# Attention a: flags looked at between a head's masked products and its maxima, biases added by GpSimd from broadcast tiles

### Which function is being tuned?

```python
def _L0_attn_a_ref(x, W_qkv, b_qkv, W_out, b_out):      # x: layer norm of (32, 256, 128)
    qkv = x @ W_qkv.T + b_qkv                           # 384 outputs, all biased
    q, k, v = ...                                       # (32, 16, 256, 8) each
    scores = jnp.einsum('bhid,bhjd->bhij', q, k) * 128 ** -0.5
    topk_scores, indices = jax.lax.top_k(scores, 76)
    attn = softmax(scores with all but the 76 largest of a row at -inf)
    out = jnp.einsum('bhij,bhjd->bhid', attn, v).reshape(32, 256, 128)
    return out @ W_out.T + b_out
x = x + _L0_attn_a_ref(_layernorm(x), ...)
```

### What does the change do?

The bias rows `bv`, `bo` and `bq` become tiles of 128 equal rows, filled by broadcasting transfers. The one-row products leave TensorE. GpSimd adds `bq` to `qtok` in each odd step, and in each even step it adds `bv` while it moves v into `vaug` (a plain copy before) and `bo` to the residual rows of the sequence, after their layer norm was taken. VectorE's `take_mom` waits for the first of these, and its add of the projected output for the last. VectorE's look at the flags moves from between the score copies of head 4 and the masked products of head 3 to just behind those products.

```diff
         ident = sb("ident", [P, P])
-        ones1 = sb("ones1", [1, P])
         wqsT = sb("wqsT", [P, CH, P])
         wksT = sb("wksT", [P, 2, P])
         bqs = sb("bqs", [P, 2, 2])
         minusrow = sb("minusrow", [P, 1])
         wvT = sb("wvT", [P, D])
-        bv = sb("bv", [1, D])
+        bv = sb("bv", [P, D])
         woT = sb("woT", [P, D])
-        bo = sb("bo", [1, D])
+        bo = sb("bo", [P, D])
         wqT = sb("wqT", [P, D])
         wqT_a = sb("wqT_a", [P, D])
...
                 sp.dma_start(pnat[:, :, :], pos.rearrange("(k p) d -> p k d", p=P)).then_inc(s_w, 16)
-                sp.dma_start(bv[:, :], b_qkv[2 * D:3 * D].rearrange("(a n) -> a n", a=1)).then_inc(s_w, 16)
-                sp.dma_start(bo[:, :], b_out.rearrange("(a n) -> a n", a=1)).then_inc(s_w, 16)
+                sp.dma_start(bv[:, :], b_qkv[2 * D:3 * D].rearrange("(a n) -> a n", a=1).to_broadcast([P, D])).then_inc(s_w, 16)
+                sp.dma_start(bo[:, :], b_out.rearrange("(a n) -> a n", a=1).to_broadcast([P, D])).then_inc(s_w, 16)
                 sp.dma_start(gbias[:, :], gate_bias.rearrange("(a n) -> a n", a=1).to_broadcast([P, NE])).then_inc(s_w, 16)
                 for e in range(2):
...
-        bq = ab("bq", [1, D])
+        bq = ab("bq", [P, D])
...
+                def biased_rows(n):
+
+                    wait(pool, s["m0c"], n + 1)
+                    pool.sem_inc(s["pgate"], 1)
+                    pool.tensor_tensor(qtok[:, :, :], qtok[:, :, :], bq[:, :].unsqueeze(1).to_broadcast([P, HALVES, D]), ALU.add).then_inc(s["qrows"], 1)
+
                 front(0)
+                pool.wait_ge(s["inid"], 32)
+                biased_rows(5)
                 guess(0, 0)
                 own.end()
...
                     outsiders(3, (6, 7))
                     if runs(t):
                         move(0, "u1", nt0[:, par, 8 * (u % 2):8 * (u % 2) + 8, :].rearrange("p h i -> p (h i)"), nt[:, 0, :])
+                    if not even and ahead:
+                        biased_rows(m0_before(bb, "qtok"))
                     if runs(t, 2):
                         wait(pool, s["okay"], t - 1)
                     outsiders(2, (0, 1))
...
                         wait(pool, s["m0c"], m0_before(bb - 1, "v") + 1)
                         wait(pool, s["pv"], 4 * (t - 2))
                         pool.sem_inc(s["pgate"], 1)
-                        pool.tensor_copy(vaug4[:, par, :, :, 0:HD].rearrange("p t h d -> p (t h) d"), vraw[:, :, :]).then_inc(s["vput"], 1)
+                        pool.tensor_tensor(vaug4[:, par, :, :, 0:HD],
+                                           vraw[:, :, :].rearrange("p (t h) d -> p t h d", t=HALVES),
+                                           bv[:, :].rearrange("p (h d) -> p h d", d=HD).unsqueeze(1).to_broadcast([P, HALVES, H, HD]),
+                                           ALU.add).then_inc(s["vput"], 1)
+                        wait(pool, s["xn"], bb + 1)
+                        pool.sem_inc(s["pgate"], 1)
+                        rows = xrow2(bb)
+                        pool.tensor_tensor(rows, rows, bo[:, :].unsqueeze(1).to_broadcast([P, HALVES, D]), ALU.add).then_inc(s["biased"], 1)
                     if u == 3:
                         own.end()
...
                 sp.dma_start(bnat[:, :], b_qkv[0:D].rearrange("(n a) -> n a", a=1), allow_slow_non_contiguous=True).then_inc(s["inid"], 16)
-                sp.dma_start(bq[:, :], b_qkv[0:D].rearrange("(a n) -> a n", a=1)).then_inc(s["inid"], 16)
+                sp.dma_start(bq[:, :], b_qkv[0:D].rearrange("(a n) -> a n", a=1).to_broadcast([P, D])).then_inc(s["inid"], 16)
...
                 def values(n):
                     use0(n)
                     for h in range(HALVES):
-                        nc.tensor.matmul(M0[:, h * P:(h + 1) * P], xT[:, h * P:(h + 1) * P], wvT[:, :], start=True, stop=False)
-                        last = nc.tensor.matmul(M0[:, h * P:(h + 1) * P], ones1[:, :], bv[:, :], start=False, stop=True)
+                        last = nc.tensor.matmul(M0[:, h * P:(h + 1) * P], xT[:, h * P:(h + 1) * P], wvT[:, :], start=True, stop=True)
                     last.then_inc(s["m0"], 1)
...
                 def q_rows(n):
                     use0(n)
                     for h in range(HALVES):
-                        nc.tensor.matmul(M0[:, h * P:(h + 1) * P], xT[:, h * P:(h + 1) * P], wqT_a[:, :], start=True, stop=False)
-                        last = nc.tensor.matmul(M0[:, h * P:(h + 1) * P], ones1[:, :], bq[:, :], start=False, stop=True)
+                        last = nc.tensor.matmul(M0[:, h * P:(h + 1) * P], xT[:, h * P:(h + 1) * P], wqT_a[:, :], start=True, stop=True)
                     last.then_inc(s["m0"], 1)
...
                         for i in range(HALVES):
-                            nc.tensor.matmul(M1[:, i * P:(i + 1) * P], oT[:, i * P:(i + 1) * P], woT[:, :], start=True, stop=False)
-                            last = nc.tensor.matmul(M1[:, i * P:(i + 1) * P], ones1[:, :], bo[:, :], start=False, stop=True)
+                            last = nc.tensor.matmul(M1[:, i * P:(i + 1) * P], oT[:, i * P:(i + 1) * P], woT[:, :], start=True, stop=True)
                         last.then_inc(s["m1"], 1)
...
-                def take_mom(b, n, q):
+                def take_mom(b, n):
                     wait(dve, s["m0"], n + 1)
                     dve.sem_inc(s["gate"], 1)
-                    wait(dve, s["m0c"], q)
+                    wait(dve, s["qrows"], b + 1)
                     V.tensor_tensor(prod[:, :, :].rearrange("p n d -> p (n d)"), M0[:, 0:T], qtok[:, :, :].rearrange("p i d -> p (i d)"),
...
                 take_g(1)
-                take_mom(0, 6, 6)
+                take_mom(0, 6)
...
                         if not runs(t, lag):
+                            next(between, None)
                             return
...
+                    def checked():
+                        if runs(t, 2):
+                            check_flags()
+                        yield
+
                     def check_flags():
                         n1 = m1_before(bb, "f0" if even else "f1")
                         wait(dve, s["m1c"], n1 + 1)
...
                             dve.sem_inc(s["gate"], 1)
                         if h == 2 and runs(t, 4):
                             normalise()
-                        if h == 4 and runs(t, 2):
-                            check_flags()
                         if front and not even:
                             if h == 1:
                                 take_g(m1_before(bb, "gram"))
                             if h == 5:
-                                take_mom(bb + 1, m0_before(bb, "mom"), m0_before(bb, "qtok") + 1)
+                                take_mom(bb + 1, m0_before(bb, "mom"))
                         if h == 7 and not even and tail:
                             wait(dve, s["m1"], m1_before(bb, "y") + 1)
+                            dve.sem_inc(s["gate"], 1)
+                            wait(dve, s["biased"], bb - 1)
                             for i in range(HALVES):
                                 n = V.tensor_tensor(xrow(bb - 2, i), xrow(bb - 2, i), M1[:, i * P:(i + 1) * P], ALU.add)
                             n.then_inc(s["m1c"], 1)
                         if h >= 1:
-                            largest(1, h - 1, chosen if h <= 2 else iter(()))
+                            largest(1, h - 1, chosen if h <= 2 else checked() if h == 4 else iter(()))
                         if h == 2:
                             for _ in chosen:
                                 pass

```

More of the change, by code:

```diff
@@ L198, in _ @@
                 pool.affine_select(out=mask_h16[:, :], in_=mask_h16[:, :], compare_op=ALU.is_ge, fill=0.0, base=0,
-                                   pattern=[[-HD, H]], channel_multiplier=1)
-                pool.memset(ones1[:, :], 1.0).then_inc(s_ones, 1)
+                                   pattern=[[-HD, H]], channel_multiplier=1).then_inc(s_ones, 1)
                 pool.wait_ge(s_ones, 2)
@@ L360, in build @@
         s = sems("a", "mv rstd xn m0 m0c m1 m1c var sig scores evac signs u0 u1 u2 thr failed flag okay "
-                      "copied turned spgate out pused pt pv on own aown pown slow oc gate pgate upper vput ini inid")
+                      "copied turned biased qrows spgate out pused pt pv on own aown pown slow oc gate pgate upper vput ini inid")
         max_rows = nc.dram_tensor("max_rows", (P, GT), f32, kind="Internal").ap()
@@ L483, in move, with xrow2 @@
                         pool.wait_ge(s[done], t + 1)
+                    def xrow2(b):
+                        if isinstance(b, int):
+                            return xres[:, b * HALVES:(b + 1) * HALVES, :]
+                        return xres[:, bass.ds(b * HALVES, HALVES), :]
                     def outsiders(lag, heads):
```

### What did one profiled run look like?

One profiled execution on the slowest core, in us unless ns is written; L12 is line 12 of the kernel. 1 busy time (PEld: TensorE's weight loads), 2 busy tenths in 40 slices (PEclk: granted clock), 3 DMA queues, 4 the chain that ended last, 5 costly groups with the idle time before them and its releaser, 6 DMA issues. The chain is left out here.

```text
span 5263.4 us, 121608 instructions
## 1 busy us (share of the span) xinstructions
PE 4658.4 (89%) x34686; PEld 3252.0 (62%) x34686; DVE 4036.3 (77%) x14232; ACT 3171.8 (60%) x10273; POOL 2510.5 (48%) x3026
## 2 busy tenths in 40 slices
PE   4588888888879888887899999899999998999998
PEld 3344444444444444443688888666666666888887
DVE  3899999999989999999588888655555555888886
ACT  3688888888868888887222222377776774222222
POOL 1466666666656666677444444311111112444444
PEclk6566666666666666666899999999999999999999
DMA  2000000000000000000334444100000001344444
GB/s 70 10 14 10 13 10 13 13 10 13 10 10 13 10 13 11 12 13 7 66 81 81 81 87 89 39 12 11 11 11 10 10 10 36 81 81 89 87 83 97
DMA packets 358576, 188.40 MB, mean 36 GB/s; under 512 B 190691, under 2 KB 346886, under 8 KB 358150
## 3 DMA queue, kind: packets, MB, share of 16 engines
q1 hardware_dynamic: 358150, 183.55, 17.3%
HBM read 147.04 MB, written 11.01 MB: 30 GB/s over the span
## 5 line engine op out<-in xcount | busy, mean ns | idle before, releaser
L854 ACT ACTIVATE junk<-SS,nt 128x256 bf16<-128x256 f32 x3072 | 1516.8, 502 | 141.8 <-POOL nt L482 96.8
L494 POOL TENSOR_SCALAR gone<-SS,mid 128x256 bf16<-128x256 f32 x1024 | 1184.7, 1172 | 628.3 <-DVEq L1041 483.4
L1204 POOL TENSOR_TENSOR f_hid<-f_g_m,f_cbs 128x256 f32<-128x256 f32 x1024 | 743.7, 726 | 852.8 <-DVE f_g_m L1449 656.9
L1304 ACT ACTIVATE f_th<-bank 128x256 f32<-128x256 f32 x1088 | 417.1, 383 | 1149.1 <-PE bank L1235 1149.1
L1234 PE MATMUL bank<-f_xTf,wgT 128*128 128x256 f32 x2176 | 692.8, 400 | 52.3 <-DVE f_g_m L1449 36.4
L1850 DVE TENSOR_REDUCE nmxb<-bank 128x2 f32<-128x512 f32 x512 | 329.6, 686 | 476.0 <-PE bank L1622 475.9
L1235 PE MATMUL bank<-f_xTf,wuT 128*128 128x256 f32 x2176 | 651.5, 381 | 0.0
L1266 PEld LDWEIGHTS bank<-wdT,f_hid 128*128 128x128 f32 x4096 | 601.6, 191 | 67.0 <-POOL f_hid L1204 12.7
L1266 PE MATMUL bank<-wdT,f_hid 128*128 128x128 f32 x4096 | 629.7, 276 | 10.5 <-POOL f_hid L1204 10.4
L854 ACT ACTIVATION_READ_ACCUMULATOR junk<-SS,nt 128x1 f32 x3072 | 597.0, 194 | 0.0
L644 PE MATMUL bank<-k,q 32*128 32x256 f32 x2048 | 422.8, 547 | 166.8 <-DVE SS L968 163.1
(11 more groups left out here) (232 smaller groups left out, 7849.0 us busy)
## 6 DMA issues: line engine op xcount, KB each, us to landing
f_cbs<-f_shares SPq DMA_DIRECT2D x512, 256.0 KB, 5.8
q4x<-q SPq DMA_DIRECT2D x64, 256.0 KB, 2.4
k4x<-k SPq DMA_DIRECT2D x64, 128.0 KB, 2.1
qrow<-q_rows SPq DMA_DIRECT2D x512, 8.0 KB
q_rows<-qTb SPq DMA_DIRECT2D x32, 128.0 KB, 1.7
out_dram<-xres SPq DMA_DIRECT2D x4, 1024.0 KB, 9.3
q4x<-max_rows SPq DMA_DIRECT2D x128, 4.0 KB
f_shares<-f_combT SPq DMA_DIRECT2D x64, 32.0 KB, 1.4
```

The lines of the kernel that those rows point to most:

```text
L494: last = pool.tensor_scalar(gone[:, h % 4, i, :], SS[:, (u - lag) % 4, c, :], mid[:, (u - lag) % 4, 0, c:c + 1], 0.0, ALU.subtract, ALU.min)
L854: nc.scalar.activation(junk[:, c % 2, :], SS[:, uu % 4, c, :], ACT.Sign, bias=bias(c), accum_out=acc[:, k, uu % 4, c:c + 1]).then_inc(s["s ...
L1204: pool.tensor_tensor(hid[:, e % NBUF, :], g_m[:, e % NBUF, :], cbs[:, par, e, :], ALU.mult).then_inc(s["hid"], 1)
```

### How long did it take before?

| | before |
|---|---|
| median of 3 runs | 5267.58 us (5265.76 to 5270.42) |
| the profiled execution's own time | 5265.15 us |
| its span | 5263.4 us |
| busy over the span | PE 89%, PEld 62%, DVE 77%, ACT 60%, POOL 48% |
| 1560 to 2000 us, inside attention a: busy of 440 us | PE 387.4, DVE 402.4, ACT 366.0, POOL 288.6 |
| granted TensorE clock there | 0.66 of full speed |

### What happened to the run time?

The edit saved 1.3% of the run time.

| | before | after |
|---|---|---|
| median (4 runs each) | 5266.67 us (5262.15 to 5270.42) | 5194.52 us (5190.74 to 5202.21) |
| ratio of the times, 95% interval | | 0.9865 (0.9848 to 0.9882) |
| span of the profiled execution | 5263.4 us | 5190.2 us |
| last add of attention a into the residual rows starts at | 2528.7 us | 2457.8 us |
| from there to the end | 2734.7 us | 2732.4 us |

What follows compares the result with a forecast made beforehand. VectorE was taken to bound attention a, idle at the flag check and before score copies. Gains of 62 us (32 x 1.2 + 16 x 1.5) less 20 us for GpSimd's adds left about 42 us: 5226 us, between 5185 and 5258.

Steps and rivals of the forecast that it cites:

- What bounds attention a: Attention a: VectorE bounds it, almost all idle time before a head's first product (49.9 us) and before score copies (40.2 us).
- The wait for the statistics at the loop's turn: End of every other pair, at the loop's turn: VectorE's wait of 3.7 us, 44.7 us in 12 waits, stays.
- The look: Flag check moved behind head 3's two masked products: covers up to 0.9 us plus some 0.3 us, about 1.2 us a pair.
- The output projection's one-row products: TensorE's unbroken run up to the late scores: four products of about 0.4 us leave, 1.5 us in every second pair.
- The products for q and v lie where TensorE has slack: TensorE's one-row products for q and v: taking them away was given no gain in the sum.
- The adds on GpSimd: GpSimd's three adds, in its idle time: hold VectorE up 0.2 us each, 0.6 us a pair, 20 us in all.
- work of its own that the change leaves alone: VectorE's remaining time in attention a, beyond the named idle time: its own work, unchanged, so no term in the sum.
- The strongest way to slower: Adds hold VectorE up their whole length, 70 us, outweighing 62 us of gains: about 5276 us; slower by over 0.2%: 0.06.

### Why was the prediction right on the direction and short on the size?

The main cause: VectorE sets attention a's pace, and the change took waits from both of its kinds at once, those at the look at the flags and those for TensorE's scores, and made its masked products shorter as well. The kernel became 72 us faster (5266.7 to 5194.5), 70.9 us of it in attention a. The moved look at the flags alone brought 27 us, the biases alone 11 us; 34 us come only when both are there. The account on VectorE is: 27.5 us less idle time ahead of the masked products and the maxima behind them, 23.2 us less ahead of the score copies, 20.5 us less in the masked products themselves (518 to 498 ns each), 10.3 us more in a new wait ahead of the product that makes the variance.

A pair below is one sequence, two groups of 8 heads, except where it is said to be of masked products: those are the two instructions that VectorE runs for each head. The loop has four steps, one for each group. The look at the flags is VectorE's `check_flags` (did a row's threshold miss?); a masked product is the `scalar_tensor_tensor` that writes `zt`, and the maxima read it; `gone` is what GpSimd computes from the scores once the look has raised `okay`; the `pick` products choose the 76th largest of a row.

**What bounds attention a.** The forecast named VectorE, with idle time at the look at the flags and at the copies of the scores: right. Those two groups held 150.8 us of idle time before and 100.1 us after (with the maxima's share). The wait for the statistics at the loop's turn, which it said would stay, stayed: 48.3 us before, 48.2 us after.

**The look: about 1.2 us a pair of groups, 38 us.** Right for the wait it spoke of: the masked products ahead of the look now start at once, and at the look VectorE's idle time fell by 42.6 us (61.3 to 18.7), 1.3 us a pair. The forecast left out that VectorE then arrives too early elsewhere. The wait for the upper threshold, which GpSimd writes for the next group's first masked products, grew by 15.0 us, and 10.3 us came ahead of TensorE's product for the variance, one score copy after the look. That leaves 17.3 us. With the look moved alone the three numbers were 36.8, 12.7 and 13.8 us; with the biases moved alone the last two were 2.0 and 0 us, so both new waits come from the look.

**The output projection's one-row products: 1.5 us in every second pair, 24 us.** Right in place: the wait for scores at the end of the loop's second step fell from 24.0 to 2.6 us, and with these products alone put back it was 17.0 us. That the whole wait for scores fell by nearly the forecast amount (23.2 us with the change, 24.1 us with the biases alone) is in part chance: at the end of the third step it fell by another 12.9 us, and at the end of the first it grew by 10.0 us.

**"The products for q and v lie where TensorE has slack."** This step failed. With these products put back and their adds left out, attention a took 40.9 us longer than with the whole change. Slack was read from a trace in which VectorE still stood at the look. Once it no longer did, TensorE was late at the end of the loop's first step, and it was so in the turns in which its granted clock there was still at the lower level: 12 of 13 turns with those products, 27.4 us of waits, against 3 turns and 7.3 us without. In the turns at the higher level that wait was zero in every kernel that was counted. The same shows in the look moved alone: 9 turns, 20.2 us. So the gain of the look was partly locked up behind TensorE, and the biases' move set it free. That the clock rose earlier because TensorE had less to do is not shown. With the look moved, the kernel that kept only q's and v's one-row products had more such turns (12) than the one that kept them all (9); with the look in its old place there were 2 with all of them and 6 with none. What sets the level in a turn stays open.

**The adds on GpSimd: 0.2 us each on VectorE, 20 us.** The forecast gave no row for the 0.2 us, and no run shows such a flat price. In the whole change the adds cost next to nothing: no pair of masked products met the start of one. The biases alone did make the masked products 20.5 us longer, so the sum was met there, but by another mechanism: 22 pairs of masked products, in which both adds of the even step began, took 1.07 us more each, and the others hardly more than before.

**The masked products as "work of its own that the change leaves alone".** This is the term that the forecast put at nothing and that came to 20.5 us. They do not keep their length, since the look releases GpSimd's `gone` operations. With the look ahead of the masked products, GpSimd started into them: 63 of 64 pairs right behind the look took more than 0.95 us, 13.9 us above 0.88 each in all; with the look behind them, none did. Over all heads 195 of 512 pairs were lengthened before, 87 after. Moving the look alone showed it: 25.6 us off the masked products, and 72 lengthened pairs.

The Trainium skill, page "SBUF — State Buffer", section "Who interferes with whom", says that a VectorE instruction with two SBUF inputs contends with a GpSimd instruction that reads SBUF, and that one with at most one, outside the 2-port modes, does not. The traces agree on which are touched: masked products (two inputs) and, with the adds doubled, the `pick` products (411 to 659 ns) got longer, while the maxima stayed at 411 to 413 ns in every run. The Trainium skill, page "SBUF — State Buffer", section "Summary: rules for kernel authors", says that of two such instructions the second to issue blocks until the first finishes. The traces do not agree for `gone`: before the change such an operation, with none running already, began within the first 0.3 us of 66 pairs of masked products, and each took about 1.10 us instead of 0.88, where one `gone` takes 1.17 us.

**The strongest way to slower** (the adds hold VectorE up for their whole length, 70 us) did not come to pass, but it is not far off where adds meet the wrong operation: with three more adds a pair of groups, attention a was 43.8 us longer, 29 us of it in the `pick` products alone. The whole kernel stayed 27 us faster than before.

Taken together: the forecast gain of 42 us came from 62 us of gains less 20 us. Measured were 72 us: 40.5 us from the same two gains (17.3 and 23.2), 20.5 us with the other sign where 20 us of loss stood, and some 10 us in small differences that no run here assigns. That the time fell inside the range is in part luck: the gains taken 22 us too high made up for part of the loss that did not come and the shorter masked products. With both gains in full the kernel would have taken about 5173 us by this sum, below the range of 5185 to 5258.

### What carries over to other kernels?

Where VectorE bounds and GpSimd works beside it, ask of each semaphore that VectorE raises which GpSimd operation it lets loose, and onto which VectorE instruction: put the raise ahead of instructions with one SBUF input, not of those with two. Slack of another engine that is read from a trace in which the bounding engine still waits is too large; take the waits away in the sum first, then ask who is late next, at the lower clock as well. Here that was TensorE in two places and GpSimd's threshold in a third. When two parts of a change take different waits out of one loop, time them together, since each alone may show little.

### What did the runs show of the hardware that was not expected?

- Adds of two SBUF inputs on GpSimd hold a masked product up much more than `gone` does: 1.07 us for a pair that two adds start in, 0.22 us for a pair in whose first 0.3 us a `gone` starts. GpSimd's own add is longer too, 853 ns against 726, in the kernel with the biases alone.
- TensorE's granted clock moved between its two levels within a step of 35 us: 0.51 from 1880 to 1894 us and 1.00 from 1894 to 1902 us, with the engine busy nearly all the time in both (13.64 of 14 us and 8.00 of 8). Eight score products took 2.08 us at one level and 1.13 at the other.
- A stage whose code was not touched changed with the program around it. Attention b took 14 us more with the output bias alone put back and 61 us more with q's and v's, the latter as waits of up to 5.5 us of TensorE ahead of its transposes, with no releaser in the trace. The cause stays open; stages have to be compared by their own times.
